# An expert stage whose gating multiplication and down projection are arranged anew

### What is the reference?

```
shared = silu(x @ sg_w.T) * (x @ su_w.T) @ sd_w.T
scores = sigmoid(x @ gate_w.T) + gate_bias
... best 4 of 8 groups, best 6 of 64 experts, weights normalised: comb (T x 64)
h      = silu(einsum('th,eih->eti', x, eg_w)) * einsum('th,eih->eti', x, eu_w)
routed = einsum('eti,ehi,te->th', h, ed_w, comb)
out    = shared + routed
```

### What was edited?

VectorE multiplies the activated gate by the up product read from PSUM (before: ScalarE copied the up product and GpSimd multiplied). ScalarE then makes a rounded copy of the weighted product (high) and GpSimd the difference (low), and the down projection is made of three fp32r passes. Its weights are split in the setup, stored in DRAM as high and low parts, and read in pieces of seven steps each turn. TensorE's step now has the order gate, weights, down, up, and down lags by eight steps. The values `v` and the down weights get memory of their own.

```diff
 NHID = 8
-WUCH = 8
+NSPL = 3
...
-        WORK, WORKR, WORKB, WORKBR = 12320 + 2 * S, 2048 + 4224 + S, 10246, S
+        WORK, WORKR, WORKB, WORKBR = 8224 + 2 * S, 6784, 10246, S
...
-        again("A", 0, 2 * 2 * 4 * P)
-        wd = piece(NJ, D)
-        wg_l = piece(NJ * P, dt=F32R)
-        wu_l = spaces[("A", F32R)][:, 0:2 * WUCH * P].rearrange("p (a b) -> p a b", b=WUCH * P)
+        WCH = 7
+        again("A", 0, 0)
+        gu_l = [[piece(WCH * P, dt=F32R) for _ in range(2)] for _ in range(2)]
+        hid_h, hid_l = piece(NSPL, S, dt=F32R), piece(NSPL, S, dt=F32R)
+        wd_hl = moe_r[:, 0:4 * WCH * P].rearrange("p (a b c) -> p a b c", b=2, c=WCH * P)
+        combT = moe_r[:, 4 * WCH * P:4 * WCH * P + S]
         sg = piece(2, S)
-        su = piece(S)
         hid = piece(NHID, S)
...
+        for c in range(4):
+            r = NQK + 4 + c
+            jobs.append((raw_wd[c], "wd", pass_on(r)[:, 0:QUARTER], pass_on(r)[:, QUARTER:HALF], r))
...
+                    elif name == "wd":
+                        sp.wait_ge(s0["split_l"], n + 1)
+                        w = slice((r - NQK - 4) * QUARTER, (r - NQK - 3) * QUARTER)
+                        for dst, src in ((wd_high, high), (wd_low, low)):
+                            sp.dma_start(dst[:, w], src.bitcast(F32)).then_inc(stored[r], 16)
...
-                for r in range(NQK + 2):
+                for r in range(NQK + 8):
                     wait_stored(sp, r)
                 sp.wait_ge(s0["w2_in_"], 16)
...
-        LC, LD = 5, 6
+        LC, LS, LD = 5, 6, 8
...
-                        def load_wu(c):
-                            w = slice(c * WUCH * P, min((c + 1) * WUCH, NJ) * P)
+                        def load_gu(c):
+                            w = slice(c * WCH * P, min((c + 1) * WCH, NJ) * P)
                             if c >= 2:
-                                sp.wait_ge(sem["u_made"], WUCH * (c - 1))
-                            sp.dma_start(wu_l[:, c % 2, 0:w.stop - w.start].bitcast(F32), wu_low[:, w]).then_inc(sem["wu_low_in"], 16)
+                                sp.wait_ge(sem["u_made"], WCH * (c - 1))
+                            for t, src in zip(gu_l[c % 2], (wg_low, wu_low)):
+                                sp.dma_start(t[:, 0:w.stop - w.start].bitcast(F32), src[:, w]).then_inc(sem[f"gu_in{c % 2}"], 16)
+
+                        def load_wd(c):
+                            w = slice(c * WCH * P, min((c + 1) * WCH, NJ) * P)
+                            if c >= 2:
+                                sp.wait_ge(sem["down_made"], WCH * (c - 1))
+                            for part, src in enumerate((wd_high, wd_low)):
+                                sp.dma_start(wd_hl[:, c % 2, part, 0:w.stop - w.start].bitcast(F32), src[:, w])\
+                                    .then_inc(sem[f"wd_in{c % 2}"], 16)
 
                         sp.wait_ge(sem["proj_made"], 4 * NP)
-                        if x_src is not None:
-                            wait_stored(sp, NQK + 2)
-                            wait_stored(sp, NQK + 3)
-                        load_wu(0)
+                        load_gu(0)
                         sp.wait_ge(sem["pv_made"], NP)
+                        load_wd(0)
                         sp.wait_ge(sem["wo_made"], NP)
-                        for c in range(NJ // WCH):
-                            w = slice(c * WCH * P, (c + 1) * WCH * P)
-                            sp.dma_start(wg_l[:, w].bitcast(F32), wg_low[:, w]).then_inc(sem["wg_low_in"], 16)
-                            sp.wait_ge(sem["wg_low_in"], 16 * (c + 1))
-                            sp.dma_start(wd[:, c * WCH:(c + 1) * WCH, :].rearrange(flat), wd_in[:, w]).then_inc(sem["wd_in_"], 16)
-                            sp.wait_ge(sem["wd_in_"], 16 * (c + 1))
-                            if c == 0:
-                                sp.wait_ge(sem["wu_low_in"], 16)
-                                load_wu(1)
-                                if x_next is not None:
-                                    if x_src is not None:
-                                        sp.wait_ge(sem["x_in_"], 16)
-                                    sp.wait_ge(sem["x0_used"], 1)
-                                    sp.dma_start(x0[:, :, :], x_next.rearrange("o (t p) d -> (o p) t d", p=P)).then_inc(sem["x_in_"], 16)
-                        for c in range(2, -(-NJ // WUCH)):
-                            sp.wait_ge(sem["wu_low_in"], 16 * c)
-                            load_wu(c)
+                        load_gu(1)
+                        load_wd(1)
+                        if x_next is not None:
+                            if x_src is not None:
+                                sp.wait_ge(sem["x_in_"], 16)
+                            sp.wait_ge(sem["x0_used"], 1)
+                            sp.dma_start(x0[:, :, :], x_next.rearrange("o (t p) d -> (o p) t d", p=P)).then_inc(sem["x_in_"], 16)
+                        for c in range(2, -(-NJ // WCH)):
+                            load_gu(c)
+                            load_wd(c)
...
                     def down(j):
-                        if j:
-                            pe.wait_ge(sem["hid_done"], j)
-                        else:
-                            pe.wait_ge(sem["act1_done"], 1)
+                        c = j // WCH
                         if j % WCH == 0:
-                            pe.wait_ge(sem["wd_in_"], 16 * (j // WCH + 1))
-                        mm(bk[6][:, :], wd[:, j, :], hid[:, j % NHID, :], start=(j == 0), stop=(j == NJ - 1)).then_inc(sem["down_made"], 1)
-
-                    def gate_up(j):
+                            pe.wait_ge(sem[f"wd_in{c % 2}"], 32 * (c // 2 + 1))
+                        pe.wait_ge(sem["hid_h_done"], j + 1)
+                        pe.wait_ge(sem["hid_l_done"], j + 1)
+                        lo = slice(j % WCH * P, (j % WCH + 1) * P)
+                        mm3(bk[6][:, :], wd_hl[:, c % 2, 0, lo], wd_hl[:, c % 2, 1, lo], hid_h[:, j % NSPL, :], hid_l[:, j % NSPL, :],
+                            start=(j == 0), stop=(j == NJ - 1)).then_inc(sem["down_made"], 1)
+
+                    def gate(j):
                         c = slice(j * P, (j + 1) * P)
+                        lo = slice(j % WCH * P, (j % WCH + 1) * P)
                         if j >= 2:
                             pe.wait_ge(sem["silu_done"], j - 1)
                         if j % WCH == 0:
-                            pe.wait_ge(sem["wg_low_in"], 16 * (j // WCH + 1))
-                        mm3(bk[j % 2][:, :], wg_h[:, c], wg_l[:, c], laneA.xT_h[:, :], laneA.xT_l[:, :]).then_inc(sem["g_made"], 1)
+                            pe.wait_ge(sem[f"gu_in{j // WCH % 2}"], 32 * (j // WCH // 2 + 1))
+                        mm3(bk[j % 2][:, :], wg_h[:, c], gu_l[j // WCH % 2][0][:, lo], laneA.xT_h[:, :], laneA.xT_l[:, :])\
+                            .then_inc(sem["g_made"], 1)
+
+                    def up(j):
+                        c = slice(j * P, (j + 1) * P)
+                        lo = slice(j % WCH * P, (j % WCH + 1) * P)
                         if j:
-                            pe.wait_ge(sem["u_kept"], j)
-                        if j % WUCH == 0:
-                            pe.wait_ge(sem["wu_low_in"], 16 * (j // WUCH + 1))
-                        lo = slice(j % WUCH * P, (j % WUCH + 1) * P)
-                        mm3(bk[2][:, :], wu_h[:, c], wu_l[:, j // WUCH % 2, lo], laneA.xT_h[:, :], laneA.xT_l[:, :]).then_inc(sem["u_made"], 1)
+                            pe.wait_ge(sem["gated"], j)
+                        mm3(bk[2][:, :], wu_h[:, c], gu_l[j // WCH % 2][1][:, lo], laneA.xT_h[:, :], laneA.xT_l[:, :])\
+                            .then_inc(sem["u_made"], 1)
...
                     def experts(t):
                         if t < NJ:
-                            gate_up(t)
+                            gate(t)
                         if 1 <= t - LC < NJ:
                             weights(t - LC)
                         if 0 <= t - LD < NJ:
                             down(t - LD)
+                        if t < NJ:
+                            up(t)
...
+                    def keep_high(j):
+                        act.wait_ge(sem["hid_done"], j) if j else act.wait_ge(sem["gated"], 1)
+                        if j >= NSPL:
+                            act.wait_ge(sem["down_made"], j - NSPL + 1)
+                        ac(hid_h[:, j % NSPL, :], hid[:, j % NHID, :], ACT.Copy).then_inc(sem["hid_h_done"], 1)
...
                         if A and j < NJ:
                             if j >= 2:
-                                act.wait_ge(sem["act1_done"], j - 1)
+                                act.wait_ge(sem["gated"], j - 1)
                             act.wait_ge(sem["g_made"], j + 1)
                             ac(sg[:, j % 2, :], bk[j % 2][:, :], ACT.Silu).then_inc(sem["silu_done"], 1)
-                            if j >= 1:
-                                act.wait_ge(sem["act1_done"], j)
```

(81 more changed lines are left out.)

### What does the profiler show before the change?

How to read it: one execution, slowest core, us unless ns; L and a number is a source line. 1 busy time by engine, 2 the same in 40 slices (tenths; PEclk the granted TensorE clock), 3 DMA queues, 4 the chain that set the end, 5 groups by cost and what they waited for, 6 DMA issues and landing times. The chain is left out here.

```text
span 3035.5 us, 30755 instructions
## 1 busy us (share of the span) xinstructions
PE 2570.2 (85%) x9760; PEld 1410.9 (46%) x9760; DVE 1864.3 (61%) x3513; ACT 1342.4 (44%) x2832; POOL 934.0 (31%) x717
## 2 busy tenths in 40 slices
PE   3997989898988989888888988889898898889554
PEld 2554544454445544455444544455444554445212
DVE  3333468735795358844687357963597546874484
ACT  2343355443554345543554435543454335544331
POOL 0113334232342314333242323423142332424241
PEclk9898989898898989989898988989898898989755
DMA  6002000200002010020002000020100200010000
GB/s 267 28 15 82 22 21 15 75 15 32 21 15 75 12 36 22 9 81 26 21 15 66 24 32 21 15 75 12 36 22 8 82 26 21 15 54 32 4 0 4
DMA packets 34837, 110.25 MB, mean 36 GB/s; under 512 B 3168, under 2 KB 12384, under 8 KB 33760
## 3 DMA queue, kind: packets, MB, share of 16 engines
q1 hardware_dynamic: 34656, 108.08, 10.6%
HBM read 97.45 MB, written 10.62 MB: 36 GB/s over the span
## 5 line engine op out<-in xcount | busy, mean ns | idle before, releaser
L1314 POOL TENSOR_TENSOR work_b<-work_b 128x512 f32<-128x512 f32 x256 | 338.7, 1324 | 655.1 <-ACT work_b L807 364.8
L1346 POOL TENSOR_TENSOR work<-work 128x512 f32<-128x512 f32 x264 | 337.9, 1280 | 515.1 <-ACT work L919 486.9
L848 ACT ACTIVATE work<-bank,work 128x128 f32<-128x128 f32 (+3 forms) x512 | 266.5, 524 | 509.4 <-DVE work L1130 507.2
L571 PE MATMUL bank<-work 64*128 64x128 f32 (+3 forms) x1024 | 441.6, 513 | 27.4 <-ACT work L848 25.5
L1230 DVE TENSOR_TENSOR work<-work,bank 128x512 f32<-128x512 f32 x256 | 175.9, 687 | 452.9 <-PE bank L702 452.9
L1130 DVE TENSOR_REDUCE work<-bank 128x1 f32<-128x128 f32 (+3 forms) x512 | 234.0, 484 | 271.6 <-PE bank L572 268.9
L1029 DVE TENSOR_TENSOR_SCAN work_b<-work_b 128x512 f32<-128x512 f32 x256 | 331.2, 1294 | 40.9 <-ACT work_b L815 39.4
L403 PE MATMUL bank<-xT_h_a,workr 128*128 128x512 f32 x784 | 323.9, 413 | 0.0
L1322 POOL TENSOR_TENSOR work<-work 128x512 f32<-128x512 f32 x128 | 195.5, 1528 | 386.8 <-DVE work L1124 386.2
L915 ACT ACTIVATE work<-bank 128x512 f32<-128x512 f32 x264 | 157.5, 597 | 336.6 <-PE bank L403 336.4
L674 PE MATMUL bank<-work 128*128 128x512 f32 x528 | 296.3, 646 | 0.0
(11 more groups left out here) (206 smaller groups left out, 4287.2 us busy)
## 6 DMA issues: line engine op xcount, KB each, us to landing
workr<-wqk_split SPq DMA_DIRECT2D x64, 512.0 KB, 3.3
workr<-wg_low SPq DMA_DIRECT2D x24, 704.0 KB, 4.2
work<-in_wd SPq DMA_DIRECT2D x24, 704.0 KB, 4.2
workr<-wu_low SPq DMA_DIRECT2D x32, 512.0 KB, 3.6
wqk_split<-workr SPq DMA_DIRECT2D x16, 256.0 KB, 11.0
work<-in_wg SPq DMA_DIRECT2D x1, 2112.0 KB, 16.5
work<-in_wu SPq DMA_DIRECT2D x1, 2112.0 KB, 21.5
wg_low<-workr SPq DMA_DIRECT2D x2, 1056.0 KB, 4.1
```

The costliest lines, as they stand in the source:

```text
L571: mm(o, q_rot[r, p % 2, rows], k_rot[r, p % 2, 0:N], start=True, stop=False)
L848: ac(prob[:, n % 2, PROB_OFF[qb]:PROB_OFF[qb] + N], o[:, c0:c0 + N], ACT.Exp, bias=nmax[:, un % 8:un % 8 + 1], accum_out=rsum[:, un % 8:un ...
L1314: Q.tensor_tensor(dBu[:, m % 2, :], du[:, i, :], Bs[:, s % 2, :], ALU.mult).then_inc(sem["dBu_done"], 1)
L1346: Q.tensor_tensor(hid[:, j % NHID, :], sg[:, j % 2, :], su, ALU.mult).then_inc(sem["act1_done"], 1)
```

### How long did it take before?

| | before |
|---|---|
| time, median of 3 runs | 3061.39 us (3058.53 to 3068.72) |
| the profiled execution: its time | 3037.25 us |
| its span | 3035.5 us |
| mean granted TensorE clock | 0.902 |
| TensorE (PE) busy | 2570.2 us, 85% |
| VectorE (DVE) busy | 1864.3 us, 61% |
| ScalarE (ACT) busy | 1342.4 us, 44% |
| GpSimd (POOL) busy | 934.0 us, 31% |

### What was predicted before the run?

TensorE was taken to set the pace in the expert stage. Losses and savings made 3 us a turn, 24 in eight turns; with 18 for setup, 3061 + 24 + 18 = 3103 us, range 3062 to 3145.

### What happened to the run time?

Change in run time: +2.6%.

The changed kernel took 3141.89 us (median of four runs, 3131.91 to 3144.14) against 3059.96 us before (median of four runs, 3056.41 to 3068.72): a ratio of 1.0257, 95% interval 1.0226 to 1.0288. It is about 82 us slower. The forecast was 3103 us, a loss of 42: the direction was right, about half of the loss was seen.

The account below looks back on a forecast made before the run.

Parts of the forecast that it names:

- The wait for routing: Start of each expert stage: ups wait for VectorE's multiplication queued behind routing, the combination turn some 6.3 us later than before.
- a lower clock there: Start of each expert stage: TensorE idles and probably restarts at the lower clock, costing 1.5 us.
- The setup: Before the first x request: load 2.1 MB of weights, split it and store 4.2 MB, about 18 us.
- The saving of the three-pass down: Steps with gate and down: down costs 0.69 instead of about 0.97 us, saving 0.28 in 25 steps, 7.0 us.
- a step without a down: Earlier in the expert stage, one step without a down gains another 1.0 us.
- the pass: TensorE in the expert stage: passes follow each other every 0.23 us, so a three-pass down should cost 0.69.
- the delay by VectorE's work for the other lane: Expert stage: VectorE's work for the other lane, until now hidden, delays single ups, 1 to 3 us.
- The end of the stage: After the last weighting: eight-step lag leaves a high copy, a low difference and a three-pass down, about 1.8 us longer.

### Why the prediction had the direction and half of the size

The main cause of the measured 82 us: VectorE's queue now holds TensorE up at both ends of the expert stage. At the start of all eight stages the multiplication of gate and up stands behind routing. At the end of seven of them a multiplication and a burst that has grown longer, the normalisation of the next input, stand ahead of the weighting that TensorE waits for, and this stop also brings TensorE's clock down to half. Between two profiled executions, 3054.6 us before and 3140.5 us after, the eight starts cost 47.7 us and the eight ends 60.6 us, the longer setup 19.9 us once; the cheaper middle gives back 37.5 us.

- **The wait for routing** was forecast at 6.3 us a stage and another 1.5 for a lower clock there, 62 us in eight. It was 47.7: right in its mechanism, 14 us too dear. TensorE stood idle 6.65 us until the first multiplication. With the multiplication put back on GpSimd the kernel was 1.0% above before instead of 2.6%, and the starts fell from 174.7 to 114.2 us. From the end of routing to the first weights the delay grew by 12.26 - 4.46 = 7.8 us, as forecast. What was not foreseen is that routing itself became 2.0 us shorter: GpSimd is idle there now, and VectorE's operations no longer stretch beside it. The granted clock was at its lower level when routing began, before as after (in the second stage of both); before, it rose 5 us later, after the change only 15 us later, behind the third up.
- **The setup** was forecast at 18 us and took 19.9 (first x requested at 64.1 instead of 44.2 us): right.
- **The saving of the three-pass down** was forecast at 0.28 us a step, 7.0 a stage, with another 1.0 from a step without a down, 64 us in eight. The middle gained 37.5. The mis-sized term is the pass: each was taken at 0.23 us, but the one behind the narrow weights matmul took 0.33, so a step fell from 2.87 to 2.70 us, 0.17 us, about 22 us less in eight stages. The second term is the delay by VectorE's work for the other lane, forecast at 1 to 3 us a turn: it was a stop of 1.06 us in the seven stages that have a lane B, when its normalisation held VectorE, beside two operations of GpSimd.

```profile
713.93 1.73 DVE L1007 TENSOR_TENSOR xB<-xB,xn_b 128x512 f32<-128x512 f32 x1
...
716.31 0.49 PE L725 MATMUL bank<-moe_r,sel_r 32*128 32x512 f32 x1 [1.06 <-DVE work L1267]
```

- **The end of the stage** is the step that failed. The forecast had only 1.8 us there, for the longer lag of the down projection. That part was about right: in the one stage without a burst in either kernel, the last, the end took 12.14 us instead of 9.90, and with the normalisation of the next input moved out of the end all eight took 12.1. But with it in place they sum to 144.8 us against 84.2 before. VectorE's burst lasted 2.92 instead of 1.81 us beside GpSimd's new subtractions, a multiplication of 0.69 us stood ahead of it, TensorE stood idle 2.77 us instead of 0.64, and the granted clock then was 0.51 over 12 us. The last steps took 2.30 us each, and 1.34 with the burst moved away. Moving that burst alone brought the ends down to 97.0 us and the kernel to 3101.97 us, 1.5% above before. The forecast priced a lower clock only at the start of a stage, where TensorE was seen to wait, and gave this burst neither a stop nor a clock.
- **That half of the loss was seen is in part luck.** The start came 14 us cheaper than its terms, the middle gave some 16 us less than its terms taken together; these two misses nearly cancel, and the end is what is left of the error.
- **Which half of the change is to blame** has no single answer. The multiplication on VectorE alone, with the down projection as it had been, gave 3139.94 us beside 3044.83 before, 2.8% more: it has the start's cost, part of the end's, and no saving. The split alone, with the multiplication on GpSimd, gave 3094.02 us, 1.0% more. With the split alone and the burst moved it was 3065.98 us, 0.6% more. The stages of that kernel were 18 us shorter in sum than before, so the cheaper down is real, but that only pays for the setup, and the stretches between its stages were 27 us longer.

The Trainium skill, page "TensorE: Matmul & The Clock Gate", Part 1, gives the array's clock as 1.2 GHz when TensorE has been idle and 2.4 GHz when it has been busy. The traces agree: the kernel before, with operations of 2.24 us added to VectorE's burst and nothing else, showed a granted clock of 0.50 behind a stop of 2.09 us, and its ends took 47 us more. They also show that the stop just ahead does not decide alone. Behind waits of 0.95 and 1.03 us at the sparse end of a stage the clock fell, behind one of 1.06 us in the dense middle it did not, nor behind 0.64 us at the end of a stage before the change.

What stays open: the stretches between the stages, mostly attention, which the change does not touch. They summed to 1699 and 1716 us in two profiles of the kernel before and to 1717 in the changed one, but to 1726 with the burst moved, to 1738 and 1743 with the split and GpSimd multiplying, and to 1738 in the kernel before with the longer burst. A long stretch shows a lower granted clock than a short one, 0.87 against 0.91, with the same matmuls in it. What makes the clock fall more often there, and whether an edit has a part in it, one profile of each does not tell.

### What carries over to other kernels?

Before moving an operation to another engine, read that engine's queue at the two ends of the stage, not in its steady middle: what stands ahead of the new operation there, and what TensorE does meanwhile. Price a stop of TensorE by the steps behind it at the lower clock as well as by its length; in a sparse tail that was more than the stop itself. A burst of small independent operations can be cut into pieces and laid into the dense steps, which here gave back about 1.1% of the time by a small edit.

### What did the runs show of the hardware?

Some VectorE operations on SBUF ran much faster when GpSimd was idle. The last scaling of the routing weights, in the kernel before with GpSimd multiplying beside it, in the timeline:

```profile
602.66 1.18 DVE L1213 TENSOR_TENSOR work<-work 128x256 f32<-128x256 f32 x1
```

and the same operation in the changed kernel, with GpSimd idle:

```profile
629.64 0.42 DVE L1242 TENSOR_TENSOR work<-work 128x256 f32<-128x256 f32 x1
```

The four pieces of the normalisation took 1.10 and 1.11 us with GpSimd idle, 1.81 beside one GpSimd operation of 1.27 us and 2.92 beside two that took 2.50. One piece took 0.33 us alone and 1.04 to 1.30 us beside a GpSimd operation. The Trainium skill, page "SBUF — State Buffer", section "SBUF: two separate sides", says that VectorE, in some of its operations, and GpSimd share a pair of ports that one of them holds for a whole instruction while the other waits. The traces agree in kind: the added 0.7 to 1.8 us are of the length of one or two GpSimd operations, and the durations of VectorE's rows hold the wait.

The first pass behind a matmul on 32 rows took 0.33 us from start to start where a pass behind another full one took 0.23, in every step of the changed kernel looked at.
